# Place matrices and selection products between two picks, and a prologue in another order

## The chip, the cores and the metric

The kernel runs on one core of a Trainium2 chip. Its engines work side by side, each through a queue of its own: PE (TensorE, matrix products), ACT (ScalarE), DVE (VectorE), POOL (GpSimd, which here issues the gathers) and SP (SyncE, which issues plain transfers). They are tied together by semaphores alone. The metric is the device time of one execution in microseconds, the median of several runs.

## What is computed

One layer of a graph network over 6250 nodes of 128 features and 206,250 edges, which come sorted by destination:

```python
h = relu(layernorm(x))
deg = max(count of edges per dst, 1)
edge_weight = (deg[src] * deg[dst]) ** -0.5
edge_msg = relu(edge_attr @ W1e + b1e) @ W2e + b2e
messages = (h[src] + edge_msg) * edge_weight[:, None]
agg = segment_sum(messages, dst)
combined = (1 + gin_eps) * h + agg
out = relu(combined @ W1n + b1n) @ W2n + b2n + h
out = out * rsqrt(mean(out * out) + eps) * rms_w
return x + out
```

## The kernel before

**Prologue.** It loads x, the edge lists and the weights, takes the layer norm (statistics on DVE for the first 28 of 49 node blocks, sums and squares on ACT for the rest), counts degrees with products of 0/1 matrices (`degree_pass`, whose seven comparisons of L550 run over 1632 columns), writes the table of node rows to memory for the gathers, and makes the fp16 table `T16` (high part by ACT at L344, low part by DVE at L631). DVE also splits the biases into bf16 parts (L465 to L483), turns the source numbers into codes (L613 to L621), and copies between types. POOL and SP wait for parts of this.

**The edge loop** (`edge_pass`) goes over 48 steps of 34 tiles of 128 edges, 18 tiles "dense" and 16 "gathered". Python unrolls it: `steps` calls `one(c, u)` for c from -1 to 49 on each engine, so each engine's program is one long list in a fixed order, and c only says which step a piece belongs to. Each step has five phases, p = 0 to 4. In the gathered tiles node rows come by indirect transfers. In the dense tiles they come by products: `pair` on DVE (two instructions at L1268, with one at L1265 for every three pairs) makes 0/1 matrices of the codes, PE counts them up (`count_pair`, L1117, nine per step), ACT copies the counts (`keep_counts`, L1211), and PE multiplies the strip with the node table (`spread_rows`, L1128). The PE order of one phase is: edge products of the phase (L1068), other sums, the odd count, the lookup for the next step (L1082), spread products, the even count.

**The lookup and the picks.** A lookup of phase p puts for each of its four tiles (two in phase 4) a row of 98 scale factors into PSUM; `pick_s` on DVE (L1281) takes one of them per edge, with an accumulator that is read out behind it. The first pick of a lookup waits for the semaphore `looked`; the picks set `s_ready`, which PE's next lookup waits for.

**DVE's order in a phase.** `one` in `pass_vector` issues: the even pair; `turn_low` (L1253) for a later lookup; the helpers of the phase in a row; all picks of the phase; the odd pair. The helpers are: phase 0, two of the `scale_gathered` products (L1309) and before everything `keep_x`; phase 1, `match_dense` (L1274) and `add_windows`; phase 2, the two place matrices (L1338) and three `scale_dense` products (L1296); phase 3, two `scale_dense`, and `match_gathered` behind the picks; phase 4, two `scale_gathered` at the very end. `add_windows` reads two column numbers from memory into registers of DVE's queue (`at`, L1313), waits for PE's windows, and adds them to the accumulator at these columns (L1321, L1323):

```python
base_g, base_d = at(c, 1), at(c, 0)
v.wait_ge(win_d_ps, c + 1)
nc.vector.tensor_tensor(acc[:, bass.ds(base_g, WIN)], ..., win_g, ALU.add).then_inc(added, 1)
v.wait_ge(added, c * 2 + 1)
nc.vector.tensor_tensor(acc[:, bass.ds(base_d, WIN)], ..., win_d, ALU.add).then_inc(added, 1)
```

`encode` (L909 to L917) makes the codes that the pairs compare with; it runs in step -1, one part per phase, between the first lookups. Behind the loop, at step 49, the relative positions are shifted for a possible further pass (L1357, L1358). An epilogue runs the two node products, the norm and the output.

Of the kernel before, what the change touches and what calls it, by code (L numbers as in the profile page):

```python
# [5 lines left out]
F16 = mybir.dt.float16  # L6
# [18 lines left out]
TD, TG = 18, 16  # L25
# [63 lines left out]
def build(nc, t):  # L89
    ctx = ExitStack()  # L90
    with ctx:
# [81 lines left out]
        low_of = take(128 * J // 2).bitcast(BF16).rearrange("p (n j) -> p n j", j=J)  # L173
# [36 lines left out]
        def by_group(a, of_heads):  # L210
# [38 lines left out]
         placed, deg_step, deg_done, zeros_ready, squared, root_ready, summed_x, mean_ready, summed_sq, low_src_ready, low_src_out, s_written, s_turned, s_kept, s_out, stored, scaled, scaled_late, scale_s, high_part, low_part, edges_free, idx_first, low_first,  # L249
# [3 lines left out]
            "placed deg_step deg_done zeros_ready squared root_ready summed_x mean_ready summed_sq low_src_ready low_src_out s_written s_turned s_kept s_out stored_rows scaled_part scaled_late scale_s high_part low_part edges_free idx_first low_first acc_clear dve_done", ctx)  # L253
# [46 lines left out]
        def begin_scalar(act):  # L300
# [34 lines left out]
            for j, (k0, k1) in enumerate(slices):  # L335
# [4 lines left out]
                if k1 * D <= 2 * S * TS:  # L340
                    act.wait_ge(edges_free, 1)
                else:
                    act.wait_ge(low_src_out, 16)
# [68 lines left out]
        def begin_vector(v):  # L412
# [52 lines left out]
            nc.vector.memset(bias_split[:, :, :], 0.0)  # L465
            v.wait_ge(bias_in, 48)
            bias_f, left_f = parts_f[:, 0, :, :], parts_f[:, 1, :, :]
            step(nc.vector.tensor_tensor(bias_f[:, 1, :], bias_f[:, 1, :], b2e_b[0:1, :], ALU.subtract))
            step(nc.vector.tensor_copy(parts[:, :, 0, :], bias_f))
            step(nc.vector.tensor_tensor(left_f, bias_f, parts[:, :, 0, :], ALU.subtract))  # L470
            step(nc.vector.tensor_copy(parts[:, :, 1, :], left_f))
            step(nc.vector.tensor_tensor(left_f, left_f, parts[:, :, 1, :], ALU.subtract))
            nc.vector.tensor_copy(parts[:, :, 2, :], left_f).then_inc(parts_ready, 1)

            top, bits = stat[:, 5, 8:9], stat[:, 5, 9:10]
            step(nc.vector.tensor_reduce(top, b2e_b[:, :], AX.X, ALU.max, apply_absolute_value=True))
            step(nc.vector.tensor_scalar(top, top, 12.0, None, ALU.add))
            step(nc.vector.tensor_scalar(bits.bitcast(I32), top.bitcast(I32), 0x7F800000, None, ALU.bitwise_and))
            step(nc.vector.tensor_copy(top, bits.bitcast(I32)))
            nc.vector.tensor_scalar(stat[:, 5, 11:12], top, float(14 << 23), None, ALU.subtract)  # L480
            step(nc.vector.tensor_scalar(stat[:, 5, 10:11], top, -1.0, float(254 << 23), ALU.mult, ALU.add))
            step(nc.vector.tensor_scalar(stat[:, 5, 10:11], stat[:, 5, 10:11], float(14 << 23), None, ALU.add))
            nc.vector.tensor_copy(x_scale[:, :].bitcast(I32), stat[:, 5, 10:12])  # L483

            def statistics(j):
                v.wait_ge(x_in[j], 16)
                for k in range(*slices[j]):
                    ins = nc.vector.bn_stats(bn[:, k, :], x_sb[:, k, :])
                step(ins)

            def scales():
# [9 lines left out]
                step(nc.vector.tensor_tensor(var, a, var_o, ALU.add))  # L501
                v.wait_ge(summed_sq, 1)
# [36 lines left out]
            def degree_pass(p):  # L539
# [3 lines left out]
                def pass_step(ins):  # L543
                    m[0] += 1
                    ins.then_inc(deg_step, 1)
                    v.wait_ge(deg_step, p * 6 + m[0])

                rel_t = rel.rearrange("p (j t) -> p j t", t=DT)
# [10 lines left out]
                v.wait_ge(placed, p + 1)  # L559
# [49 lines left out]
            v.wait_ge(src_in, 32)  # L609
# [3 lines left out]
            nc.vector.tensor_copy(row_f, row_i)  # L613
            step(nc.vector.tensor_copy(src_d, src_d.bitcast(I32)))
# [6 lines left out]
            step(nc.vector.scalar_tensor_tensor(out=flat[2], in0=flat[1], scalar=-float(NBLK), in1=src_d, op0=ALU.mult, op1=ALU.add))  # L621
            step(nc.vector.tensor_copy(s_parts[:, 0:NBLK], stat[:, 2, :]))
# [319 lines left out]
def edge_pass(nc, t, loop, table, s_kp, low_src, T16, acc, rel_s, rel_d, lo_h, iota_l, hi_f, code, s_parts, off, base_f, base_i,  # L942
# [8 lines left out]
    with ExitStack() as st:  # L951
# [292 lines left out]
        def pass_vector(v):  # L1244
# [31 lines left out]
            def pick_s(c, u, k):  # L1276

                v.wait_ge(looked, look_of(c * UL + k))
                for j in range(2):
                    at_slot, at = slice(2 * k + j, 2 * k + j + 1), (2 * (k % 2) + j) * LK  # L1280
                    ins = nc.vector.scalar_tensor_tensor(  # L1281
                        out=loop.picked[:, at:at + LK], in0=iota_h[:, :], scalar=hi_f[:, column(c), at_slot],
                        in1=look_ps[:, at:at + LK], op0=ALU.is_equal, op1=ALU.mult, accum_out=s_d[:, u, at_slot])
                ins.then_inc(s_ready, 1)
# [49 lines left out]
            def places(c):  # L1334
                if not (isinstance(c, int) and c < 1):
                    v.wait_ge(win_g_ps, c)
                for a, scale in ((1, 1.0 / SCALE_S), (2, 1.0)):
                    nc.vector.tensor_scalar(place[:, a, :], iota[:, :], off[:, a, column(c)].unsqueeze(1) if isinstance(c, int)  # L1338
                                            else off[:, a, column(c)], scale, ALU.is_equal, ALU.mult).then_inc(place_ready, 1)
# [13 lines left out]
            def one(c, u):  # L1353
                for p in range(NPH):
                    last = p == NPH - 1
                    if c == S + 1 and p == 0:
                        nc.vector.tensor_scalar(rel_s[:, :, :], rel_s[:, :, :], float(-W), None, ALU.add)  # L1357
                        step(nc.vector.tensor_scalar(rel_d[:, :, :], rel_d[:, :, :], float(-W), None, ALU.add))  # L1358
                    if live(c - 2) and p == 0:
                        keep_x(c - 2)  # L1360
                    if c == -1 and p < 4:
                        encode(nc, p, code, hi_f, rel_d, loop.scratch, step)
# [20 lines left out]
                    if live(c + 1):  # L1383
# [84 lines left out]
```

## Time and profile before

| | us |
|---|---|
| median of 3 runs (1464.75 to 1468.36) | 1465.59 |
| the profiled execution | 1465.12 |
| its span, first to last instruction | 1463.4 |
| until the first lookup's preparation, about | 93 |
| from the first count product to the last window sum | 1307.4 |
| epilogue, about | 51.6 |
| PE busy over the span | 1134.1 (77%) |
| DVE busy | 980.1 (67%) |
| POOL busy | 788.6 (54%) |
| ACT busy | 712.4 (49%) |

A row of the timeline gives start, length, engine, line, operation, out<-in with shapes, how often, and in brackets the idle time of the engine before it and what ended it. "Remote" there is a signal for which the profile has no record of the instruction that gave it. DVEq is DVE's queue: register reads and waits which take no time of the engine itself. Ends of matrix products are modelled.

### The profile page before, as it was taken

The page shows a single profiled execution, that of the slowest core. Times are in us where ns is not written, and L with a number is a line of the kernel's source. Part 1 is how long each engine was busy: PE and PEld are TensorE (multiplying, and loading weights), DVE is VectorE, ACT ScalarE, POOL GpSimd, SP SyncE. Part 2 cuts the span into 40 slices and gives each one's busy share as a digit, 9 for nine tenths or more (in the row PEclk, how much of TensorE's full clock was granted, in tenths as well). Part 3 has the DMA queues.
Part 4 walks back from the last instruction along what each step waited for, and adds up shares of the span by engine and source line. Part 5 has one row for each costly group of instructions (what it writes and reads, how often), then busy time and mean ns, then how long its engine had stood idle before and what let it go on. Part 6 is the DMA issues. An engine that isn't in the chain of part 4 may idle for free. (4 is left out here: it accounts for less than half of the span.)

```text
span 1463.4 us, 33990 instructions
## 1 busy us (share of the span) xinstructions
PE 1134.1 (77%) x12051; PEld 867.8 (59%) x12051; DVE 980.1 (67%) x4067; ACT 712.4 (49%) x1313; POOL 788.6 (54%) x790
## 2 busy tenths in 40 slices
PE   0517788888887877888878888887887888888886
PEld 0515566666656666666656666666666665567664
DVE  6896576566666666666656666676665766666638
ACT  7545444454444444444444444454454444444525
POOL 1154656556656555556546556545555555555435
PEclk9999999999999999989989999999999999999998
DMA  5053333433433333333333333333334334333155
GB/s 186 23 213 95 110 100 100 120 91 99 121 102 92 115 102 100 107 101 102 107 99 98 107 101 99 107 97 104 102 97 109 97 97 119 101 87 101 36 210 177
DMA packets 60613, 158.37 MB, mean 108 GB/s; under 512 B 16819, under 2 KB 24550, under 8 KB 60064
## 3 DMA queue, kind: packets, MB, share of 16 engines
q1 hardware_dynamic: 35504, 103.53, 21.8%
q0 software_dynamic: 23936, 49.45, 14.4%
q10 hardware_dynamic: 1008, 3.21, 0.6%
q8 instruction: 100, 1.64, 0.5%
q14 instruction: 65, 0.53, 0.1%
HBM read 149.43 MB, written 6.69 MB: 107 GB/s over the span
## 5 line engine op out<-in xcount | busy, mean ns | idle before, releaser
L1042 POOL DMA_INDIRECT arena<-node_rows,idx x748 | 745.5, 997 | 562.3 <-issue 187.2
L1211 ACT ACTIVATE arena<-bank 128x686 f16<-128x686 f32 x432 | 392.9, 909 | 486.7 <-PE bank L1117 384.0
L1281 DVE SCALAR_TENSOR_TENSOR arena<-iota_h,hi_f,bank 128x98 f32<-128x98 f32 x864 | 223.7, 313 | 425.3 <-PE bank L1082 245.9
L1117 PE MATMUL bank<-arena 128*128 128x343 f16 x864 | 229.5, 348 | 202.3 <-ACT arena L1211 128.2
L1128 PE MATMUL bank<-t_words,arena 128*126 128x256 f16 x2352 | 321.8, 285 | 7.8 <-DVE arena L1331 3.6
L1203 ACT ACTIVATE arena<-bank 128x512 f32<-128x512 f32 (+1 forms) x432 | 226.2, 571 | 199.6 <-remote 141.0
L1268 DVE TENSOR_SCALAR arena<-iota_c,code 128x343 f16<-128x343 f16 x864 | 303.2, 424 | 1.0 <-PE bank L1117 1.0
L1128 PEld LDWEIGHTS bank<-t_words,arena 128*126 128x126 f16 x2352 | 269.8, 144 | 14.5 <-issue 13.7
L1117 PEld LDWEIGHTS bank<-arena 128*128 128x128 f16 x864 | 81.0, 132 | 272.9 <-issue 263.1
L1068 PE MATMUL bank<-w1e,arena 64*128 64x128 f32 x3264 | 236.7, 283 | 1.3 <-issue 1.2
L1068 PEld LDWEIGHTS bank<-w1e,arena 64*128 64x128 f32 x3264 | 230.5, 199 | 4.2 <-issue 0.3
L1107 PE MATMUL bank<-arena 128*32 128x256 f32 x1536 | 115.1, 384 | 13.5 <-issue 11.6
L1253 DVE TENSOR_SCALAR arena<-arena,part_f 128x516 f16<-128x516 f16 (+1 forms) x240 | 104.8, 437 | 0.8 <-DVE t_words L631 0.6
L1082 PE MATMUL bank<-s_parts,arena 128*128 128x98 f16 x864 | 81.4, 215 | 30.2 <-DVE arena L1253 22.3
L1082 PEld LDWEIGHTS bank<-s_parts,arena 128*128 128x128 f16 x864 | 62.3, 101 | 66.5 <-DVE arena L1253 22.8
L1095 PE MATMUL bank<-arena 128*32 128x128 f32 x1728 | 92.4, 348 | 6.6 <-issue 6.6
L1107 PEld LDWEIGHTS bank<-arena 128*32 128x32 f32 x1536 | 57.1, 109 | 55.7 <-issue 34.7
L1062 PE MATMUL bank<-bias_split,ones_bf 64*128 64x512 bf16 (+2 forms) x480 | 88.8, 366 | 0.2 <-issue 0.2
L1095 PEld LDWEIGHTS bank<-arena 128*32 128x32 f32 x1728 | 69.4, 139 | 21.7 <-issue 14.2
L1265 DVE TENSOR_TENSOR arena<-lo_h,iota_l 128x768 f16<-128x768 f16 x144 | 79.2, 550 | 1.9 <-PE bank L1117 1.9
L1296 DVE TENSOR_TENSOR arena<-arena 128x128 f32<-128x128 f16 (+1 forms) x240 | 72.6, 353 | 0.0
L1281 DVE DVE_READ_ACCUMULATOR arena<-iota_h,hi_f,bank 128x1 f32 x864 | 71.9, 83 | 0.0
(200 smaller groups left out, 856.9 us busy)
## 6 DMA issues: line engine op xcount, KB each, us to landing
arena<-low_src SPq DMA_DIRECT2D x50, 588.0 KB, 7.8
arena<-in_attr SPq DMA_DIRECT2D x48, 512.0 KB
arena<-in_attr SPq DMA_DIRECT2D x48, 448.0 KB
arena<-node_rows,idx POOLq DMA_INDIRECT x748
arena<-in_attr SPq DMA_DIRECT2D x48, 128.0 KB
node_rows<-arena SPq DMA_DIRECT2D x1, 3160.5 KB, 8.9
arena<-in_x ACTq DMA_DIRECT2D x7, 448.0 KB, 11.0
arena<-in_x SPq DMA_DIRECT2D x6, 512.0 KB, 13.8
```

The costliest lines, as they stand in the source:

```text
L1042: nc.gpsimd.indirect_dma_start(out=edge_rows[:, u, j, 0:ROW], out_offset=None, in_=table, in_offset=bass.IndirectOffsetOnAxis(ap=idx[:, c, ...
L1068: mm = nc.tensor.matmul(z_bank[:, at:at + D], attr[rowsof, u, pair, :], w1e[rowsof, :], start=False, stop=j == len(pairs) - 1)
L1082: mm = nc.tensor.matmul(look_ps[:, at:at + LK], low_t[:, (c * NPH + p) % RL, nth * 128:(nth + 1) * 128], s_parts[:, :], start=True, stop=True)
L1095: mm = nc.tensor.matmul(sum_d_ps[g * GW:(g + 1) * GW, :], sel_d[:, first + g, :], r_d[:, first + g, :], start=k == 0, stop=k == UD - 1 - g ...
L1107: mm = nc.tensor.matmul(sum_g_ps[g * GW:(g + 1) * GW, :], sel_g[:, first + g, :], edge_rows[:, u, first + g, 1:XW], start=i == 0, stop=i = ...
L1117: mm = nc.tensor.matmul(pair_bank[:, j * 512:j * 512 + CW], low_oh[:, (u + 2 * p // LB) % 2, :, 2 * p % LB + j], code_oh[:, p % PB, j, :, ...
L1128: mm = nc.tensor.matmul(x_sum[0:XC, 0:2 * D], strip[:, u, k, :], T16[:, k, :], start=k == 0, stop=k == NBLK - 1)
L1203: nc.scalar.activation(out.rearrange("p (j o) d -> p o j d", o=2), z[:, :, j0:j0 + n // 2, :], ACT.Relu).then_inc(r_ready, 1)
L1211: nc.scalar.activation(strip[:, u, :, 2 * p * W:2 * p * W + 2 * W].rearrange("p k (t w) -> p t k w", t=2), pair_bank[:, :].rearrange("p (t ...
L1253: nc.vector.tensor_scalar(low_t[:, (c * NPH + p) % RL, 0:LOW_ROWS * run].rearrange("p (a r) -> p a r", a=LOW_ROWS), low_b[:, u, LOW_AT[p]: ...
L1268: ins = nc.vector.tensor_scalar(code_oh[:, p % PB, j, :, 0:W], iota_c[:, :].rearrange("p (k w) -> p k w", w=W), code[:, column(c), 2 * p + ...
L1281: ins = nc.vector.scalar_tensor_tensor(out=loop.picked[:, at:at + LK], in0=iota_h[:, :], scalar=hi_f[:, column(c), at_slot], in1=look_ps[: ...
```

## The change

In the loop, the helpers of a phase no longer stand in a row ahead of the picks: each stands ahead of one pick, `pick_s` makes one pick at a time, and the wait for the lookup stays with the first pick. One `scale_dense` goes from phase 2 to phase 3, `match_gathered` from behind the picks of phase 3 to ahead of its last, and the two `scale_gathered` of phase 4 from behind the odd pair to ahead of the two picks. The shift for a further pass goes from step 49 to step 48, with a coding behind it.

In the prologue, the bias work goes behind the first half of the norm's statistics; the comparisons of the degree pass read a new fp16 copy of the positions; two conversions to float go from DVE to ACT; ACT's copies of the table wait for `edges_free` in all cases; the coding goes from step -1 of the loop to the end of the prologue, with other scratch space.

```diff
@@ prologue
+        low_words = take(128 * J // 2)
+        rel_16 = low_words[:, 0:S * TS // 2].bitcast(F16)
...
+            act.wait_ge(src_in, 32)
+            for b in (src_row, src_d):
+                nc.scalar.activation(b, b.bitcast(I32), ACT.Copy).then_inc(src_real, 1)
             root(stat[:, 1, :], deg[:, :], 2)
...
-            nc.vector.memset(bias_split[:, :, :], 0.0)
...
                 step(nc.vector.tensor_tensor(var, a, var_o, ALU.add))
+                bias_parts()
                 v.wait_ge(summed_sq, 1)
...
-                rel_t = rel.rearrange("p (j t) -> p j t", t=DT)
+                v.wait_ge(placed, p + 1)
+                pass_step(nc.vector.tensor_copy(rel_16, rel))
+                rel_t = rel_16.rearrange("p (j t) -> p j t", t=DT)
...
-            nc.vector.tensor_copy(row_f, row_i)
-            step(nc.vector.tensor_copy(src_d, src_d.bitcast(I32)))
...
+            for part in range(4):
+                encode(nc, part, code, hi_f, rel_d, steps_of(low_words[:, 0:S * TD], TD), step)
@@ pass_vector
-            def pick_s(c, u, k):
-                v.wait_ge(looked, look_of(c * UL + k))
-                for j in range(2):
+            def pick_s(c, u, k, j):
+                if j == 0:
+                    v.wait_ge(looked, look_of(c * UL + k))
...
-            def places(c):
-                if not (isinstance(c, int) and c < 1):
+            def place_at(c, a):
+                if a == 1 and not (isinstance(c, int) and c < 1):
                     v.wait_ge(win_g_ps, c)
...
-                    if live(c - 1) and p == 0:
-                        scale_gathered(c - 1, 1 - u, 2)
-                        scale_gathered(c - 1, 1 - u, 3)
-                    if live(c) and p == 1:
-                        match_dense(c)
-                    if live(c - 2) and p == 1:
-                        add_windows(c - 2)
-                    if live(c - 1) and p == 2:
-                        places(c - 1)
-                    if live(c) and p in (2, 3):
-                        for j in (range(0, 3) if p == 2 else range(3, UD)):
-                            scale_dense(c, u, j)
-                    if live(c + 1):
-                        for k in range(LOOKS[p], LOOKS[p + 1]):
-                            pick_s(c + 1, 1 - u, k)
-                    if live(c) and p == 3:
-                        match_gathered(c)
+                    for i in range(2 * (LOOKS[p + 1] - LOOKS[p])):
+                        if live(c - 1) and p == 0 and i < 2:
+                            scale_gathered(c - 1, 1 - u, 2 + i)
+                        if live(c) and p == 1 and i == 0:
+                            match_dense(c)
+                        if live(c - 2) and p == 1 and i == 1:
+                            add_windows(c - 2)
+                        if live(c - 1) and p == 2 and i < 2:
+                            place_at(c - 1, 1 + i)
+                        if live(c) and p == 2 and i >= 2:
+                            scale_dense(c, u, i - 2)
+                        if live(c) and p == 3 and i < 3:
+                            scale_dense(c, u, 2 + i)
+                        if live(c) and p == 3 and i == 3:
+                            match_gathered(c)
+                        if live(c) and last:
+                            scale_gathered(c, u, i)
+                        if live(c + 1):
+                            pick_s(c + 1, 1 - u, LOOKS[p] + i // 2, i % 2)
+                    if c == S and p == 0:
+                        nc.vector.tensor_scalar(rel_s[:, :, :], rel_s[:, :, :], float(-W), None, ALU.add)
+                        step(nc.vector.tensor_scalar(rel_d[:, :, :], rel_d[:, :, :], float(-W), None, ALU.add))
+                        for part in range(4):
+                            encode(nc, part, code, hi_f, rel_d, loop.scratch, step)
...
-                    if live(c) and last:
-                        scale_gathered(c, u, 0)
-                        scale_gathered(c, u, 1)
```

## Rows read from the trace of the kernel before

**Rows 1.** Busy time by stretch: bounds, PE, PEld, DVE, ACT, POOL, clock, DMA.

```profile
104.40:1411.80 1307.40, 1073.11 (x11646) 823.36 (x11646) 855.59 (x3756) 623.25 (x1008) 726.80 (x733) 0.94 0.36 101
```

**Rows 2.** Groups by line: busy, mean ns of one | idle before, by releaser.

```profile
L1117 PE MATMUL bank<-arena 128*128 128x343 f16 x864 | 229.5, 348 | 202.3 <-ACT arena L1211 128.2 <-issue 72.4 <-DVE arena L1268 0.7
...
L1281 DVE SCALAR_TENSOR_TENSOR arena<-iota_h,hi_f,bank 128x98 f32<-128x98 f32 x864 | 223.7, 313 | 425.3 <-PE bank L1082 245.9 <-remote 179.0
```

**Rows 3.** Timeline of DVE, phases 1 and 4 of one step.

```profile
899.95 0.28 DVE L1321 TENSOR_TENSOR acc<-acc,bank 128x128 f32 x1
900.37 0.29 DVE L1323 TENSOR_TENSOR acc<-acc,bank 128x128 f32 x1
901.54 0.32 DVE L1281 SCALAR_TENSOR_TENSOR arena<-iota_h,hi_f,bank 128x98 f32<-128x98 f32 x1 [0.89 <-PE bank L1082]
...
902.50 0.73 DVE L1268 TENSOR_SCALAR arena<-iota_c,code 128x343 f16<-128x343 f16 x2
...
918.06 0.32 DVE L1281 SCALAR_TENSOR_TENSOR arena<-iota_h,hi_f,bank 128x98 f32<-128x98 f32 x1 [3.70 <-remote]
```

**Rows 4.** Timeline of PE, the same step: counts 0, 5 and the next 0.

```profile
891.54 0.49 PE L1117 MATMUL bank<-arena 128*128 128x343 f16 x2
...
904.13 0.51 PE L1117 MATMUL bank<-arena 128*128 128x343 f16 x2 [0.15 <-ACT arena L1211]
...
918.48 0.50 PE L1117 MATMUL bank<-arena 128*128 128x343 f16 x2
```

**Rows 5.** DVE's queue, 890 to 902 us: ns min/median/max, first and last start.

```profile
L1313 DVEq TENSOR_LOAD <-base_i x2: 298/302/306, 897.1 to 897.8; - x2
...
L1321 DVEq FUSED_REGOPS  x1: 52/52/52, 898.5 to 898.5; - x1
```

**Rows 6.** DVE's queue, 914 to 918.6 us: waits of the `scale_gathered` of phase 4.

```profile
L1308 DVEq EVENT_SEMAPHORE  x2: 49/50/50, 918.1 to 918.2; - x2
```

**Rows 7.** Timeline of PE in two other steps.

```profile
782.34 0.49 PE L1117 MATMUL bank<-arena 128*128 128x343 f16 x2
...
795.68 0.51 PE L1117 MATMUL bank<-arena 128*128 128x343 f16 x2 [0.15 <-ACT arena L1211]
...
809.19 0.50 PE L1117 MATMUL bank<-arena 128*128 128x343 f16 x2
...
865.53 0.50 PE L1117 MATMUL bank<-arena 128*128 128x343 f16 x2
...
878.87 3.02 PE L1128 MATMUL bank<-t_words,arena 128*126 128x256 f16 x14
```

**Rows 8.** Timeline of DVE in the prologue and at the end of the loop.

```profile
17.05 0.48 DVE L465 MEMSET bias_split<- 128x512 uint32 x1
...
20.82 5.91 DVE L488 BATCH_NORM_STATS2 bn<-arena 128x6 f32<-128x128 f32 x28
...
35.26 0.19 DVE L503 TENSOR_SCALAR stat<-stat 128x49 f32<-128x49 f32 x1 [3.69 <-ACT arena L314]
...
39.30 6.52 DVE L550 TENSOR_SCALAR arena<-t_words 128x1632 bf16<-128x1632 f32 x7 [0.88 <-issue]
...
78.31 0.62 DVE L613 CAST t_words<-t_words 128x882 f32<-128x882 int32 x1
...
85.24 7.09 DVE L631 TENSOR_TENSOR t_words<-arena,t_words 128x896 f16<-128x896 f32 x7
...
98.78 1.12 DVE L915 SCALAR_TENSOR_TENSOR code<-code,arena 128x864 f32<-128x864 f32 x1
...
1406.02 0.29 DVE L1321 TENSOR_TENSOR acc<-acc,bank 128x128 f32 x1 [6.13 <-PE bank L1154]
...
1407.04 0.58 DVE L1357 TENSOR_SCALAR rel_s<-rel_s 128x1632 int16<-128x1632 int16 x1
```

**Rows 9.** Timeline of ACT: the root of the degrees.

```profile
68.77 0.24 ACT L320 ACTIVATE stat<-deg 128x49 f32<-128x49 f32 x1 [11.35 <-DVE deg L581]
```

**Rows 10.** Timeline of PE: the second lookup of the opening.

```profile
96.52 0.48 PE L1082 MATMUL bank<-s_parts,arena 128*128 128x98 f16 x4 [2.52 <-DVE arena L1281]
```

More of the change, by code:

```diff
@@ L463, in begin_vector @@
             ins.then_inc(found, 1)
-            nc.vector.memset(bias_split[:, :, :], 0.0)
[L466 to L483, printed above, removed]
             def statistics(j):
@@ L489, in statistics, with bias_parts @@
                 step(ins)
+            def bias_parts():
+                nc.vector.memset(bias_split[:, :, :], 0.0)
+                v.wait_ge(bias_in, 48)
+                bias_f, left_f = parts_f[:, 0, :, :], parts_f[:, 1, :, :]
+                step(nc.vector.tensor_tensor(bias_f[:, 1, :], bias_f[:, 1, :], b2e_b[0:1, :], ALU.subtract))
+                step(nc.vector.tensor_copy(parts[:, :, 0, :], bias_f))
+                step(nc.vector.tensor_tensor(left_f, bias_f, parts[:, :, 0, :], ALU.subtract))
+                step(nc.vector.tensor_copy(parts[:, :, 1, :], left_f))
+                step(nc.vector.tensor_tensor(left_f, left_f, parts[:, :, 1, :], ALU.subtract))
+                nc.vector.tensor_copy(parts[:, :, 2, :], left_f).then_inc(parts_ready, 1)
+                top, bits = stat[:, 5, 8:9], stat[:, 5, 9:10]
+                step(nc.vector.tensor_reduce(top, b2e_b[:, :], AX.X, ALU.max, apply_absolute_value=True))
+                step(nc.vector.tensor_scalar(top, top, 12.0, None, ALU.add))
+                step(nc.vector.tensor_scalar(bits.bitcast(I32), top.bitcast(I32), 0x7F800000, None, ALU.bitwise_and))
+                step(nc.vector.tensor_copy(top, bits.bitcast(I32)))
+                nc.vector.tensor_scalar(stat[:, 5, 11:12], top, float(14 << 23), None, ALU.subtract)
+                step(nc.vector.tensor_scalar(stat[:, 5, 10:11], top, -1.0, float(254 << 23), ALU.mult, ALU.add))
+                step(nc.vector.tensor_scalar(stat[:, 5, 10:11], stat[:, 5, 10:11], float(14 << 23), None, ALU.add))
+                nc.vector.tensor_copy(x_scale[:, :].bitcast(I32), stat[:, 5, 10:12])
             def scales():
@@ L1274, in match @@
                 return nc.vector.tensor_tensor(to, here.unsqueeze(1).broadcast_to((128, GW, n)), iota_r[:, :, 0:n], ALU.is_equal)
-            def pick_s(c, u, k):
-                v.wait_ge(looked, look_of(c * UL + k))
-                for j in range(2):
[L1280 to L1284, printed above, removed]
+            def pick_s(c, u, k, j):
+                if j == 0:
+                    v.wait_ge(looked, look_of(c * UL + k))
+                at_slot, at = slice(2 * k + j, 2 * k + j + 1), (2 * (k % 2) + j) * LK
+                ins = nc.vector.scalar_tensor_tensor(
+                    out=loop.picked[:, at:at + LK], in0=iota_h[:, :], scalar=hi_f[:, column(c), at_slot],
+                    in1=look_ps[:, at:at + LK], op0=ALU.is_equal, op1=ALU.mult, accum_out=s_d[:, u, at_slot])
+                if j == 1:
+                    ins.then_inc(s_ready, 1)
             def match_dense(c):
@@ L1332, in keep_x @@
                                         ALU.add).then_inc(x_ready, 1)
-            def places(c):
-                if not (isinstance(c, int) and c < 1):
+            def place_at(c, a):
+                if a == 1 and not (isinstance(c, int) and c < 1):
                     v.wait_ge(win_g_ps, c)
-                for a, scale in ((1, 1.0 / SCALE_S), (2, 1.0)):
-                    nc.vector.tensor_scalar(place[:, a, :], iota[:, :], off[:, a, column(c)].unsqueeze(1) if isinstance(c, int)
-                                            else off[:, a, column(c)], scale, ALU.is_equal, ALU.mult).then_inc(place_ready, 1)
+                nc.vector.tensor_scalar(place[:, a, :], iota[:, :], off[:, a, column(c)].unsqueeze(1) if isinstance(c, int)
+                                        else off[:, a, column(c)], (None, 1.0 / SCALE_S, 1.0)[a], ALU.is_equal, ALU.mult).then_inc(place_ready, 1)
             n = [0]
```

21 lines of the change are left out of this document (7 added, 14 removed).

## The prediction

> **What bounds the kernel now.** I read the time by stages first. The edge loop, from the first product of counts to the last window sum, takes 1307.40 of the 1463.4 us and holds PE busy for 1073.11 us of it, DVE for 855.59 [rows 1]; a step is about 27 us and there are 48. PE is the busiest engine, yet not a full one, so the second view is who waits for whom. PE's largest wait stands before the count products of L1117: 202.3 us, of which ACT's copy of the product before ended 128.2 and DVE only 0.7 [rows 2]. DVE in turn sits idle 425.3 us before the picks of L1281, always for PE's lookup [rows 2]. So DVE is a server with spare time: it prepares ahead, waits for the lookup of a phase, picks, and prepares again. What the reader is to look for is not how much DVE does, but what it does before a lookup lands (free) and what after it (seen by PE if PE comes to need it).
>
> Third view, one step in order of time. In phase 1 DVE adds the two windows at 899.95 and 900.37, then waits 0.89 us for the lookup, makes four picks from 901.54 on, and starts the pair of code matrices at 902.50, which takes 0.73 [rows 3]. So the matrices are ready at 903.23, and PE takes them in the count product at 904.13 [rows 4]: 0.90 us of cover. I call that product count 5.
>
> **The change, part by part.** *Loop, order.* The same DVE instructions run, and a pick still costs 0.24 us ((902.50 - 901.54) / 4, [rows 3]). The next instruction starts where the pick leaves off in either order, so the mixing itself saves nothing. What changes is the side of the wait on which work stands. Of each phase's helpers only the first stays ahead of the wait for the lookup; the others now follow the first pick. In phases 0, 2, 3 and 4 these are products and place matrices of 0.2 to 0.3 us each, at most three behind a wait, and the next lookup or count comes later than that; phase 2 even gets one product less, since phase 3 takes it. I cost them at nothing. Their cover is DVE's own idle time before the picks, 3.70 us in the phase at 918.06 [rows 3]; where it fails, 0.3 us a step would show, 13 us in all, and that is in the upper end of the range.
>
> Phase 1 is different. Its helpers are the match (0.4 us, still ahead) and `add_windows`, which now stands between pick 0 and pick 1. It reads two base columns from memory into registers, and those reads are work of DVE's queue, not of its engine. They run from 897.1 to 898.5, 1.4 us, in this step [rows 5], hidden now because the queue has run ahead: the add they serve starts only at 899.95. In the new order they stand behind a pick that waits for a semaphore. The queue doesn't pass a waiting pick: the event waits of L1308, which come six instructions behind the pick of 918.06, start at 918.1 although that pick had waited 3.70 us and what they wait for is set a phase or more earlier in the program [rows 3, 6]. So after pick 0 come 1.4 us of reads, of which 0.24 lie beside the pick, then 0.42 from the first add to the second and up to 0.29 for the second [rows 3]: 1.16 + 0.42 + 0.25 = 1.8 us before pick 1 may start. Queued behind are three picks, the matrices for count 5 and all of phase 2's preparation. The matrices come at 905.0 instead of 903.23, count 5 waits 0.9 us longer, in 45 steps (2 to 46): 40 us if all of it stays. Bounds: 0 (the reads pass the pick) and 1.8 less 0.90.
>
> *How much of it stays.* The trace has a natural experiment. The step that starts at 891.54 comes to count 5 after 12.59 us and lasts 26.94 (to 918.48) [rows 4]. The step at 782.34 comes to it after 13.34 and lasts 26.85 [rows 7]. Being 0.75 us late there cost nothing: PE's later waits in phases 3 and 4 took it up. 21 of 45 steps have the early form, 9 the late one; for those that are late already there is less left, and the delay is now 0.9 in all. I keep a third of it, 0.3 us a step, 45 x 0.3 = 13.5 us; the ends are 0 and 0.9.
>
> *Opening.* DVE is the path until 92.3 us (85.24 + 7.09) with few gaps [rows 8]. (a) The bias work of 17.05 to 20.82, 3.77 us, moves into the 3.69 us in which DVE waits for ACT's squares at 35.26; all ahead of it, the statistics that start those squares among it, comes 3.7 us sooner, so the gap moves with it: -3.6. SP's 12 small loads that take the biases on come as much later; they and the index load queued behind them are wanted only when the loop starts. (b) Two conversions to float of 0.62 us go to ACT, which is idle 11.35 us before its root at 68.77 [rows 9]: -1.2 on DVE. (c) The seven comparisons of L550 over 1632 columns, 6.52 us in f32, read an fp16 copy: a TENSOR_SCALAR of 1632 two-byte columns took 0.58 at L1357, a four-byte one 0.93 at L550. So 7 x 0.35 saved less a copy of about 0.93: -1.5, or +0.9 if the odd runs of 17 of the output stop the faster rate. (d) The codes, three passes like the 1.12 us at 98.78 and two like the 0.62 at 78.31, 4.6 us, move ahead of L631 at 85.24: +4.6; they leave the first five lookups, where PE waits for DVE (2.52 us at 96.52 [rows 10]): -3.3, as some round trip between the lookup and the pick then shows in their place. Sum: -3.6 - 1.2 - 1.5 + 4.6 - 3.3 = -5.0, between -2.4 and -6 [rows 8].
>
> *End.* At step 48 the shift (0.58 and one like it) and a second coding, 5.8 us, go where DVE idles 6.13 us before the add of 1406.02 [rows 8]: 0, and 0.5 if that idle time is shorter.
>
> **Sum.** The profiled execution took 1465.12 us, with 1463.4 of span. -5.0 + 13.5 + 0.5 = +9.0, so 1474.1 there; the median of the runs is 0.5 above it: 1474.5.
>
> **The rivals.** *B, nothing is taken up*: each 0.9 us stays, since count 5 stands in the one queue that all later products go through. 45 x 0.9 - 5 = +36, 1501. Against it stand the two steps of [rows 4, 7]. *C, not slower: the reads pass the waiting pick.* Then the loop is as it was and only the opening remains: 1465.6 - 5 = 1460. It decides at the sequence in phase 1: if the reads start before the lookup lands, the delay is 0.42 + 0.25 us and the 0.90 covers it. Against it stands [rows 6]; for it, that what I read there is about event waits, not reads. The Trainium skill (Perfetto Trace Analysis, the section on the per-instruction lifecycle) has an instruction of this engine pushed into a wait queue, after which the sequencer decodes the next one while the semaphores are still open. By that rule C is the outcome, about 1460; the starts in [rows 6] do not agree with it. *D, faster: the added gap changes the form of the step.* Twelve steps are like that of 865.53: the 14 spread products right behind count 5 drag on for 3.02 us, and yet the step ends after 26.01, the shortest of the three forms [rows 7, 4], since a later wait is gone. If the gap before count 5 draws most of the other 33 steps into that form, 0.7 us each, the loop loses 23: 1465.6 - 23 - 5 = 1437. Nothing in the trace says that the gap would do so.
>
> **How the numbers follow.** Forecast 0.45, its own range 1464 to 1486; B 0.20; C 0.20; D 0.15. About 0.3% (4.4 us) is what a measurement of this kernel tells from no change, so the bounds are 1461.2 and 1470. Slower: 0.33 of the forecast and all of B, 0.53. Same: 0.10 and 0.08 of C, 0.18. Faster: 0.02, 0.12 of C, 0.15 of D, 0.29. The range 1449 to 1504 leaves out most of D and the top of B.
>
> **What would show it.** Right: in phase 1 the first add starts 1.3 to 1.5 us after pick 0, the register reads start with or after pick 0, and L1117 has a wait for DVE's L1268 of some 0.5 to 1 us a step in place of 0.7 us in all. The statistics start at 17 us, the codes stand before L631, the first lookups follow each other at under 2 us. Wrong: reads that start before pick 0 (C), a loop longer by all that DVE causes (B), or a loop whose L1117 waits shrank (D). A slower opening would refute (a) to (d), above all L550 at 0.93 still.

## The result, and the profile after

The changed kernel takes 1481.64 us (median of 10 runs, 1474.42 to 1488.29) against 1465.95 for the kernel before (10 runs, 1459.11 to 1470.27): a ratio of 1.0106, interval 1.0082 to 1.013. That is 15.7 us slower, where the forecast was 9.0. The profiled execution took 1472.84 us, less than any of the ten, with a span of 1471.1, 7.7 above that of before. Where those 7.7 us lie follows from four views.

The stretch from the first count product to the last step's end, in the columns of [rows 1]:

```profile
99.37:1419.50 1320.13, 1041.14 (x11646) 797.93 (x11646) 864.11 (x3761) 626.94 (x1008) 715.46 (x733) 0.97 0.36 100
```

It starts 5.0 us sooner (99.37 for 104.40) and is 12.7 us longer (1320.13 for 1307.40); the sum is the 7.7. PE is busy 32 us less in it and its granted clock rose from 0.94 to 0.97 [rows 1], so the added time is waiting.

The waits of PE, and the largest wait of DVE that is not one for a lookup (total us, times, longest):

```profile
PE bank L1126 <- ACT arena L1220: 169.7, 96, 3.3
PE bank L1126 <- DVE arena L1277: 54.7, 81, 1.5
...
PE bank L1126 <- issue: 20.9, 30, 1.2
...
DVE acc L1331 <- issue: 53.1, 46, 1.8
```

The count products (L1117 before, L1126 now) waited 0.7 us for DVE's matrices [rows 2] and wait 54.7 now, 47.3 of it before count 5. DVE itself stands still for 53.1 us ahead of the first window add, 46 times. Where that is, the timeline of DVE shows (start, length; in brackets the idle time before), for the opening, phase 1 of one step, and the end of the loop:

```profile
17.09 5.90 DVE L472 BATCH_NORM_STATS2 bn<-arena 128x6 f32<-128x128 f32 x28
...
28.59 0.48 DVE L477 MEMSET bias_split<- 128x512 uint32 x1 [0.17 <-DVE stat L507]
...
33.58 0.47 DVE L522 RECIPROCAL stat<-stat 128x49 f32<-128x49 f32 x1 [1.04 <-ACT stat L322]
...
36.14 1.01 DVE L556 CAST arena<-t_words 128x1632 f16<-128x1632 f32 x1 [0.89 <-issue]
37.19 3.69 DVE L559 TENSOR_SCALAR arena<-arena 128x1632 bf16<-128x1632 f16 x7
...
77.91 0.61 DVE L918 TENSOR_SCALAR arena<-rel_d 128x864 f32<-128x864 f32 x1
...
83.24 7.09 DVE L640 TENSOR_TENSOR t_words<-arena,t_words 128x896 f16<-128x896 f32 x7
...
901.57 0.32 DVE L1290 SCALAR_TENSOR_TENSOR arena<-iota_h,hi_f,bank 128x98 f32<-128x98 f32 x1 [3.21 <-PE bank L1091]
901.81 0.08 DVE L1290 DVE_READ_ACCUMULATOR arena<-iota_h,hi_f,bank 128x1 f32 x1
903.00 0.29 DVE L1331 TENSOR_TENSOR acc<-acc,bank 128x128 f32 x1 [1.11 <-issue]
903.42 0.29 DVE L1333 TENSOR_TENSOR acc<-acc,bank 128x128 f32 x1
903.63 0.31 DVE L1290 SCALAR_TENSOR_TENSOR arena<-iota_h,hi_f,bank 128x98 f32<-128x98 f32 x1
...
904.34 0.73 DVE L1277 TENSOR_SCALAR arena<-iota_c,code 128x343 f16<-128x343 f16 x2
...
1414.63 0.29 DVE L1331 TENSOR_TENSOR acc<-acc,bank 128x128 f32 x1 [1.82 <-issue]
```

The reader is to look at 901.57: the lookup has landed, the first pick runs, and then nothing for 1.11 us. The queue's own rows for that time (ns min/median/max, first and last start) say what it does:

```profile
L1323 DVEq TENSOR_LOAD <-base_i x2: 298/299/300, 901.6 to 902.2; - x2
L1323 DVEq FUSED_REGOPS  x2: 190/190/190, 901.9 to 902.5; - x2
L1323 DVEq SEQ_ASSERT  x2: 23/23/23, 902.1 to 902.8; - x2
```

It reads the two columns, from 901.6 on, just behind the pick that had waited. The first add stands 1.43 us behind the pick (median of 45 steps 1.45), the second pick 2.06. On PE the same step reads (counts 0, 5, next 0):

```profile
890.98 0.50 PE L1126 MATMUL bank<-arena 128*128 128x343 f16 x2
...
905.12 0.54 PE L1126 MATMUL bank<-arena 128*128 128x343 f16 x2 [1.24 <-DVE arena L1277]
...
918.78 0.50 PE L1126 MATMUL bank<-arena 128*128 128x343 f16 x2
```

This step has count 5 later than most, at 14.14. Over 46 steps the median time from count 0 to count 5 (start of the weight load to start of the weight load) goes from 12.68 to 13.61 us, 0.93 later. The mean step goes from 27.11 to 27.35 in these two profiles.

### The profile page after: what moved, and what is told of

The parts are those of the page before. It is cut to its first block and busy times, and to the rows that moved or that the text cites. A ratio compares the mean times of both kernels' runs of the same rounds, so it can differ in the third digit from the quotient of the medians.

```text
span 1471.1 us, 33992 instructions
## 1 busy us (share of the span) xinstructions
PE 1102.2 (75%) x12051; PEld 842.4 (57%) x12051; DVE 985.6 (67%) x4071; ACT 717.8 (49%) x1315; POOL 777.3 (53%) x790
## 3 DMA queue, kind: packets, MB, share of 16 engines
q10 hardware_dynamic: 1008, 3.21, 0.6%
## 5 line engine op out<-in xcount | busy, mean ns | idle before, releaser
L1051 POOL DMA_INDIRECT arena<-node_rows,idx x748 | 734.2, 981 | 586.1 <-PE bank L1126 176.2
L1220 ACT ACTIVATE arena<-bank 128x686 f16<-128x686 f32 x432 | 392.8, 909 | 513.3 <-PE bank L1126 418.7
L1290 DVE SCALAR_TENSOR_TENSOR arena<-iota_h,hi_f,bank 128x98 f32<-128x98 f32 x864 | 253.4, 311 | 383.2 <-PE bank L1091 197.5
L1126 PE MATMUL bank<-arena 128*128 128x343 f16 x864 | 230.4, 349 | 245.8 <-ACT arena L1220 169.7
L1212 ACT ACTIVATE arena<-bank 128x512 f32<-128x512 f32 (+1 forms) x432 | 226.1, 571 | 182.7 <-remote 129.2
L1137 PEld LDWEIGHTS bank<-t_words,arena 128*126 128x126 f16 x2352 | 261.1, 140 | 24.9 <-issue 24.0
L1126 PEld LDWEIGHTS bank<-arena 128*128 128x128 f16 x864 | 81.1, 133 | 318.5 <-issue 238.6
L1077 PE MATMUL bank<-w1e,arena 64*128 64x128 f32 x3264 | 234.0, 281 | 2.2 <-issue 2.2
L1077 PEld LDWEIGHTS bank<-w1e,arena 64*128 64x128 f32 x3264 | 228.5, 197 | 5.6 <-issue 1.5
L1116 PE MATMUL bank<-arena 128*32 128x256 f32 x1536 | 100.1, 382 | 7.3 <-issue 7.1
L1306 DVE TENSOR_TENSOR arena<-arena 128x128 f32<-128x128 f16 (+1 forms) x240 | 84.4, 353 | 0.1
L1104 PE MATMUL bank<-arena 128*32 128x128 f32 x1728 | 77.1, 298 | 9.0 <-issue 9.0
L1116 PEld LDWEIGHTS bank<-arena 128*32 128x32 f32 x1536 | 54.6, 109 | 37.4 <-issue 14.3
L1319 DVE TENSOR_TENSOR arena<-arena 128x128 f32<-128x128 f16 x192 | 72.7, 380 | 0.2
```

Source lines behind the costliest of these rows:

```text
L1051: nc.gpsimd.indirect_dma_start(out=edge_rows[:, u, j, 0:ROW], out_offset=None, in_=table, in_offset=bass.IndirectOffsetOnAxis(ap=idx[:, c, ...
L1077: mm = nc.tensor.matmul(z_bank[:, at:at + D], attr[rowsof, u, pair, :], w1e[rowsof, :], start=False, stop=j == len(pairs) - 1)
L1116: mm = nc.tensor.matmul(sum_g_ps[g * GW:(g + 1) * GW, :], sel_g[:, first + g, :], edge_rows[:, u, first + g, 1:XW], start=i == 0, stop=i = ...
L1126: mm = nc.tensor.matmul(pair_bank[:, j * 512:j * 512 + CW], low_oh[:, (u + 2 * p // LB) % 2, :, 2 * p % LB + j], code_oh[:, p % PB, j, :, ...
L1137: mm = nc.tensor.matmul(x_sum[0:XC, 0:2 * D], strip[:, u, k, :], T16[:, k, :], start=k == 0, stop=k == NBLK - 1)
L1212: nc.scalar.activation(out.rearrange("p (j o) d -> p o j d", o=2), z[:, :, j0:j0 + n // 2, :], ACT.Relu).then_inc(r_ready, 1)
```

## The experiments

The runs went to several chips. On two of them the kernel before takes 1507 to 1508 us (1508 below), on the others 1466 to 1469 (1466 below), so each ratio is to the kernel before on the same chip, and times are compared only where that one agrees.

| run | order of DVE's helpers | opening | before, us | this, us | ratio (interval) |
|---|---|---|---|---|---|
| first comparison | changed kernel | changed | 1465.95 | 1481.64 | 1.0106 (1.0082 to 1.013) |
| e1 | changed, adds ahead | changed | 1507.97 | 1476.28 | 0.9776 (0.9744 to 0.9809) |
| e2 | changed, reads ahead | changed | 1507.97 | 1484.24 | 0.9845 (0.9808 to 0.9882) |
| e3 | all in rows | changed | 1507.97 | 1503.54 | 0.9955 (0.993 to 0.9979) |
| e4 | rows, adds between | before | 1507.97 | 1520.38 | 1.0074 (1.0044 to 1.0104) |
| e5 | changed kernel | changed | 1507.31 | 1492.77 | 0.9911 (0.9879 to 0.9943) |
| e6 | changed, adds ahead | changed | 1507.31 | 1475.80 | 0.9793 (0.9766 to 0.982) |
| e7 | mixed in phases 3, 4 | changed | 1507.31 | 1494.52 | 0.9914 (0.9884 to 0.9945) |
| e8 | mixed in phases 0, 2 | changed | 1507.31 | 1464.30 | 0.9709 (0.9682 to 0.9736) |
| e9 | mixed in phase 2 | changed | 1465.79 | 1454.93 | 0.9932 (0.9907 to 0.9956) |
| e10 | rows, late pair | changed | 1465.79 | 1472.69 | 1.0044 (1.0014 to 1.0074) |
| e12 | rows, later pair | changed | 1469.43 | 1472.27 | 1.0028 (1.0007 to 1.0049) |

**e1: the adds ahead of the waiting pick.**

```diff
-                        if live(c - 2) and p == 1 and i == 1:
+                        if live(c - 2) and p == 1 and i == 0:
                             add_windows(c - 2)
```

> The changed kernel with one edit: add_windows of phase 1 stands ahead of the first pick again (its register reads and both adds); everything else stays between picks. Theory 1 (the reads and adds behind the waiting pick are all of the loop's loss): the opening's gain of 5.0 us is left alone, so 0.9966 of the kernel before, about 1461 us; the PE wait of L1126 for DVE's pairs of L1277 falls from 54.7 us to under 5. Rival (mixing the other helpers with the picks costs as well, by later lookups): the wait for L1277 falls just so, but the time stays at 1470 us or more. Rival (the loss isn't from phase 1 at all): about 1481 us.

PE's wait for the pairs falls from 54.7 us to this, as the mechanism asks:

```profile
PE bank L1126 <- DVE arena L1277: 1.1, 3, 0.7
```

But the time fell below all three expectations, 31.7 us under the kernel before where 5 were looked for. So the reads are not all: the other helpers' new places gain here.

**e2: the reads alone ahead.**

```diff
...
+                        if live(c - 2) and p == 1 and i == 0:
+                            bases = at(c - 2, 1), at(c - 2, 0)
                         if live(c - 2) and p == 1 and i == 1:
-                            add_windows(c - 2)
+                            add_windows(c - 2, *bases)
```

> The changed kernel with the two register reads alone put ahead of the first pick of phase 1; the two adds stay between pick 0 and pick 1. Theory 1: the first add then follows pick 0 at 0.24 us instead of 1.44, so pick 1 starts 0.9 us after pick 0 instead of 2.07 and the pair for count 5 is ready about 0.2 us before it is wanted: count 5 stands as early as before, 0.9966 to 0.998 of the kernel before, 1461 to 1463 us. Rival (the adds on the engine matter as much as the reads): half of the loss of the loop stays, about 1471 us.

The timeline of DVE in phase 1 does what was expected: the hole behind the pick is gone, and the second pick stands 0.87 us behind the first.

```profile
901.01 0.32 DVE L1290 SCALAR_TENSOR_TENSOR arena<-iota_h,hi_f,bank 128x98 f32<-128x98 f32 x1 [2.76 <-PE bank L1091]
...
901.25 0.28 DVE L1330 TENSOR_TENSOR acc<-acc,bank 128x128 f32 x1
901.67 0.29 DVE L1332 TENSOR_TENSOR acc<-acc,bank 128x128 f32 x1
901.88 0.31 DVE L1290 SCALAR_TENSOR_TENSOR arena<-iota_h,hi_f,bank 128x98 f32<-128x98 f32 x1
```

So the hole of 1.1 us was the reads and nothing else. The time, 1484.24, is again below what was expected, but 8 us above e1 on the same chip (the intervals just meet, at 0.981): the adds, with 0.63 us of delay that the cover should have taken, may cost something too. PE's wait for the pairs is down to 1.8 us here, so where these 8 us arise is open. Against the 17.0 us that adds and reads cost together (e5 less e6, below) they are about half, so the expectation's rival, that half of the loss stays with the adds, is not excluded.

**e3: all helpers in rows again, behind the changed opening.**

```diff
-                    for i in range(2 * (LOOKS[p + 1] - LOOKS[p])):
-                        if live(c - 1) and p == 0 and i < 2:
-                            scale_gathered(c - 1, 1 - u, 2 + i)
...
+                    if live(c - 1) and p == 0:
+                        scale_gathered(c - 1, 1 - u, 2)
+                        scale_gathered(c - 1, 1 - u, 3)
...
```

> The changed prologue with DVE's loop order of the kernel before (helpers in a row ahead of the picks; the shift and the coding for a further pass stay at step 48). Theory 1: 5.0 us less than the kernel before, 0.9966, about 1461 us, and within 0.2% of the kernel with add_windows ahead. Rival (the mixing of the other helpers by itself gains or loses): this kernel differs from the one with add_windows ahead by 0.3% or more. Rival (an earlier start of the loop is given back in it): about 1466 us.

The opening gains 4.4 to 6.8 us (medians, and ratio), as forecast. But e1 on the same chip is 27 us quicker. The first rival holds: the mixing by itself changes the loop.

**e4: the kernel before with the adds between the first two picks.**

```diff
...
                 for j in range(2):
+                    if j == 1 and between is not None:
+                        add_windows(between)
...
-                    if live(c - 2) and p == 1:
-                        add_windows(c - 2)
...
```

> The kernel before with one edit: add_windows stands between the first and the second pick of phase 1, all else as it was. Theory 1: the whole loss of the loop in the changed kernel, 15.7 + 5.0 = 20.7 us, so 1487 us or 1.014 of the kernel before, and a wait of PE's L1117 for DVE's pairs of some 50 us. Rival (all the moved helpers share the loss): 1.003 to 1.008, 1470 to 1478 us.

It loses 12.4 us, and the wait is there:

```profile
PE bank L1117 <- DVE arena L1268: 59.5, 69, 1.6
```

So this one move makes the kernel before slower, by 0.28 us a step (12.4 / 45). Theory 1 had 1.014, which lies outside the interval. The time is in the rival's range; its reason, that the other helpers share the loss, fits those of phases 3 and 4 at most (e6 less e8, below), while those of 0 and 2 gain.

**e5 and e6: the changed kernel as it is, and e1's edit of it, side by side.**

> The changed kernel itself, beside the next three on one chip. If the other helpers' mixing gains here what the pair of runs before this showed (0.9776 against 0.9955) and the register reads cost the 1.0 us a step of count 5 in full, it stands 3% above the kernel with add_windows ahead, so at 1.007 of the kernel before. If the reads cost what the kernel before showed (1.0074, 12.4 us), it stands at 0.986 of the kernel before. If the gain of the mixing belongs to one kind of chip alone, it is at 1.0106 as in the first comparison.

> The kernel with add_windows ahead of the first pick, again, beside the changed kernel. Theory (mixing the other helpers gains, the reads lose): under 0.985 of the kernel before, and under the changed kernel by the price of the reads, 0.45 to 0.9 us a step (20 to 40 us). Rival (its 0.9776 came from that chip): 0.9955 to 1.0.

The adds and reads between picks cost 1492.77 - 1475.80 = 17.0 us, 0.38 a step of the 0.93 by which count 5 is late, and a little under the 20 to 40 expected. And the sign of the whole change is another on this chip: 0.9911, faster.

**e7 and e8: which of the other phases.** The helpers of the phases not named stand in rows ahead of the picks (phase 1 always); e8 and e9 differ from this in the list of phases, and in that their third selection product stays in phase 2 (in e7 it goes to phase 3, as in the changed kernel):

```diff
-                    for i in range(2 * (LOOKS[p + 1] - LOOKS[p])):
+                    mixed = p in (3, 4)
+                    row = range(2 * (LOOKS[p + 1] - LOOKS[p]))
+                    for i in row:
+                        here = range(i, i + 1) if mixed else row if i == 0 else ()
...
```

> The changed prologue; helpers between picks in phases 3 and 4 alone (with the third selection product moved to phase 3), in a row ahead of the picks in 0, 1 and 2. In the traces the stretches of half clock behind the wait before count 8 fall from 29 (row order) to 9 (mixed order) in the loop. Theory: that change of phases 3 and 4 carries the gain, so this kernel is within 0.4% of the one with add_windows ahead. Rival (phases 0 and 2 carry it): this kernel is at 0.9955 of the kernel before.

> The changed prologue; helpers between picks in phases 0 and 2 alone, in a row in 1, 3 and 4. Theory (phases 3 and 4 carry the gain): 0.9955 of the kernel before, as the row order gave. Rival (phases 0 and 2 carry it, the picks of the lookup coming 0.6 us earlier): within 0.4% of the kernel with add_windows ahead.

The theory of the traces falls: phases 0 and 2 carry the gain, 0.9709, which is more than the rival's 0.4% below the kernel with the adds ahead. Mixing 3 and 4 on top of them takes 11.5 us back (e6 less e8; the third selection product, which e6 has in phase 3, is part of this difference). In the traces PE's waits before count 8 sum to 120.6 us in e3 and 20.6 in e8, while those before count 7 grow from 7.8 to 54.8. Along with the time goes the clock. The loops of e3 and e8, in the columns of [rows 1]:

```profile
98.62:1448.67 1350.05, 1086.88 (x11646) 844.09 (x11646) 860.58 (x3761) 625.61 (x1008) 714.60 (x733) 0.92 0.33 98
```

```profile
99.19:1410.75 1311.56, 1064.03 (x11646) 804.26 (x11646) 862.03 (x3761) 621.61 (x1008) 706.46 (x733) 0.98 0.36 101
```

In e3 PE falls to the lower of its two levels 52 times in the loop, 34 of them later than 21 us into a step, behind the wait before count 8; in e8 18 times, 4 of them there. The lower clock of e3 can be a cause of its longer loop or follow from its waits; no run separates the two.

**e9 and e10: phase 2 alone, and a late pair without mixing.** The last edge product of phase 3 (L1077), count 7 and count 8 follow each other on PE, and ACT must take both products in between. e9 mixes phase 2; e10 puts the same helpers, all but the first, behind the four picks (against e3):

```diff
                         place_at(c - 1, 1)
-                        place_at(c - 1, 2)
-                    if live(c) and p in (2, 3):
-                        for j in (range(0, 3) if p == 2 else range(3, UD)):
+                    if live(c) and p == 3:
+                        for j in range(3, UD):
                             scale_dense(c, u, j)
...
                             pick_s(c + 1, 1 - u, k, 1)
+                    if live(c - 1) and p == 2:
+                        place_at(c - 1, 2)
+                    if live(c) and p == 2:
+                        for j in range(0, 3):
+                            scale_dense(c, u, j)
```

> The changed prologue; helpers between picks in phase 2 alone, in a row in all others. In the kernel with phases 0 and 2 mixed (0.9709), count 7 came 1.5 to 2.2 us behind the last edge product of phase 3 in 30 of 44 steps, and ACT got that product's signal 1.9 us behind it; in the row order count 7 came 0.6 us behind it and the signal 4.0 us. Theory (the four helpers behind the waiting pick hold count 7 back, and the signal then comes earlier): phase 2 alone gives the gain, 0.968 to 0.974 of the kernel before. Rival (phase 0 carries it): 0.9955.

> The changed prologue and the row order, but in phase 2 the second place matrix and the three selection products stand behind all four picks, ahead of the pair for count 7: nothing stands between two picks, and the pair is as late as in the mixed order. Theory (a held-back count 7 is the cause, not the mixing): within 0.4% of the kernel with phase 2 mixed, 0.968 to 0.976 of the kernel before. Rival (what helps is that helpers and picks alternate): 0.9955. Rival (picks that come 1.1 us earlier than in the mixed order help further): 0.965 or less.

Phase 2 alone gives 0.9932 where the kernel before takes 1466: 10.9 us (6.4 to 13.6 by the interval), of which the opening has 5, if it gains here what it gained in the first pair of profiles. The theory's 0.968 to 0.974 is missed, and the rival's 0.9955 lies just inside the interval; both were worked out on chips of 1508, and phase 0 alone was not run. The late pair gives 1.0044, so its theory falls too: where these four helpers stand is worth 17.8 us on one chip (e10 less e9). Two steps of e9 on PE and ACT (PE: count 6, edge products, count 7, count 8; ACT: L1220 takes count 6, L1212 the edge products) show two forms of one step:

```profile
597.11 0.50 PE L1126 MATMUL bank<-arena 128*128 128x343 f16 x2
...
597.76 1.06 PE L1077 MATMUL bank<-w1e,arena 64*128 64x128 f32 x16
600.45 0.51 PE L1126 MATMUL bank<-arena 128*128 128x343 f16 x2 [1.63 <-ACT arena L1220]
...
602.51 0.50 PE L1126 MATMUL bank<-arena 128*128 128x343 f16 x2
...
650.01 0.50 PE L1126 MATMUL bank<-arena 128*128 128x343 f16 x2
...
650.67 1.05 PE L1077 MATMUL bank<-w1e,arena 64*128 64x128 f32 x16
652.62 0.51 PE L1126 MATMUL bank<-arena 128*128 128x343 f16 x2 [0.89 <-ACT arena L1220]
...
657.25 0.51 PE L1126 MATMUL bank<-arena 128*128 128x343 f16 x2 [2.41 <-ACT arena L1220]
```

```profile
599.40 0.90 ACT L1220 ACTIVATE arena<-bank 128x686 f16<-128x686 f32 x1 [2.78 <-remote]
600.27 1.09 ACT L1212 ACTIVATE arena<-bank 128x512 f32<-128x512 f32 x2
...
651.57 0.91 ACT L1220 ACTIVATE arena<-bank 128x686 f16<-128x686 f32 x1 [2.05 <-PE bank L1126]
655.22 1.09 ACT L1212 ACTIVATE arena<-bank 128x512 f32<-128x512 f32 x2 [2.75 <-remote]
```

ACT takes count 6 and then the edge products in both, and count 7 waits for ACT's copy of count 6. In the first, ACT gets count 6 2.29 us after it began (599.40 - 597.11), and the edge products are there as soon as that copy is done: count 8 comes 4.75 us after they began. In the second, ACT gets count 6 after 1.56 us, but then waits 2.75 us for the edge products, and count 8 comes after 6.58. In e9, 20 of 44 steps have the first form (mean 26.61 us) and 17 the second (27.46); in e8 30 have the first; in e10 none has, and 32 have the second. So e9's gain over e10 goes with this form of the step. I took count 7's lateness for its cause, with e10 falling just short of it: count 7 stands 1.2 us behind the edge products there, 1.9 in the first form.

**e12: the pair later still.** To e10:

```diff
-                    if live(c) and p == 3:
-                        for j in range(3, UD):
-                            scale_dense(c, u, j)
...
-                        for j in range(0, 3):
+                        for j in range(0, UD):
```

> As the kernel with the late pair, but all five selection products of the dense tiles (the two of phase 3 too) stand behind the picks of phase 2 and ahead of the pair for count 7: nothing stands between two picks, and the pair is 0.55 us later still. There, and in the kernel with phase 2 mixed, a count 7 that came 1.0 to 1.5 us behind the last edge product of phase 3 was followed by a signal to ACT at 3.89 us and a step of 27.5 us; one at 1.5 to 2.2 us by a signal at 1.8 us and a step of 26.6 us. Theory (the lateness of count 7 decides, with a threshold near 1.5 us, whatever makes it late): most steps have the signal at 1.8 to 1.9 us, and the time is 12 us or more below the late pair's: 0.993 of the kernel before or less where that one takes 1466 us, 0.98 or less where it takes 1508 us. Rival (it is the alternation of helpers and picks): 1.004 or more where the kernel before takes 1466 us, 0.9955 or more where it takes 1508 us.

The theory falls as far as the pair goes. The time is 1.0028, and the rival's 1.004 lies inside its interval (1.0007 to 1.0049). 0.55 us more work on DVE did not move count 7 (still 1.0 to 1.5 us behind the edge products in 24 steps, none later), since it is ACT's take of count 6 that holds it: by the medians count 7 starts 0.14 us after that copy ends, in e8, e9, e10 and e12 alike, and 0.73 or more after the pair is done. So count 7's own lateness was not varied. Lateness of the pair is not what brings the better form; helpers between the picks of phase 2 do. Why ACT then gets count 6 some 0.7 us later and the edge products some 2 us sooner is open and was not tried.

**e11: the kernel before, profiled on another chip.**

> The kernel before itself, for its profile on this chip. Theory: if its time is near 1508 us, ACT gets the signal of phase 3's last edge product 4.0 us behind it (3.15 in the first profile, 1465 us), and the wait before count 8 is longer by as much. Rival: the longer time is spread over all phases.

It took 1468.98 us there, so this is the 1466 us kind of chip again, and its theory was not tried. With e3 the comparison can be made in part: in the row order ACT takes the edge products of phase 3 a median of 3.15 us behind the start of PE's last weight load for them in the first profile of before and in e11, and 4.02 in e3, on the chip of 1508. The difference, 0.87 us in 46 steps, would be 40 us of the 42 between the chips. But this delay does not go with the time elsewhere: it is 3.89 in e10, on a chip of 1466, at 1472.69 us, and 2.54 in e4, on the chip of 1508, at 1520.38. So where the 42 us lie is not shown, and the cause on the chip itself was not found. The whole run's granted clock of the kernel before differs little between the kinds, 0.926 to 0.946 in the runs beside e1 and e5 and 0.937 to 0.954 in those beside e9 and e12.

## Why the prediction was right, and where not

**The bound and the mechanism in phase 1: right.** The reads start with the pick, as [rows 6] let expect; the first add stands 1.45 behind it (1.3 to 1.5 forecast), the second pick 2.06 (pick 1 was to stand 0.24 + 1.8 = 2.04 behind pick 0), count 5 is 0.93 later (0.9 forecast), and PE waits 54.7 us for the pairs, 1.2 a step, a little over the 0.5 to 1 named. Rival C, at 0.20, is out: the pick of 901.57 had waited 3.21 us, and the reads start at 901.6, with it. By the rule of the Trainium skill (Perfetto Trace Analysis, the section on the per-instruction lifecycle), that the sequencer decodes on while an instruction waits, the reads would have started before the lookup landed; here they do not. e1 and e2 show that these reads are the hole.

**How much of it stays: right in size, where it was run.** A third was kept, 13.5 us. e4 gives 12.4 and e5 less e6 gives 17.0, both on chips of 1508; on the kind of chip of the forecast this term was not measured by itself. Rival B, all of it, 40 us, is out by both. The two steps on which the third rested show that lateness can be taken up, not how much.

**The opening: right, -5.0 in the profile and -5.0 forecast.** Its parts, each against [rows 8]: the statistics start at 17.09, the bias work runs at 28.59 in the former gap, and the stage of the comparisons starts at 36.14 for 39.30, 3.2 gained of 3.6. Copy and comparisons take 1.01 + 3.69 = 4.70 for 6.52, 1.8 gained of 1.5. L640 starts at 83.24 for 85.24, with the codes (from 77.91) ahead of it, and the lookups behind it take 99.37 - 90.33 = 9.04 us where they took 12.07, 3.0 of 3.3. One bound was added up wrongly: with the slow comparisons of (c) the sum is -2.6, not -2.4.

**The end: right.** The add at 1414.63 stands 1.82 behind the moved coding, the reads again; PE's wait before the last turn of the sums grows from 0.55 to 0.78 us, within the 0.5 allowed.

**The step that failed: "the mixing itself saves nothing", with the helpers of phases 0, 2, 3 and 4 at nothing.** They change the loop in both directions. Phases 0 and 2 gain 37 us where the kernel before takes 1508 (e8 against e3, 0.9709 for 0.9955, two chips of the same base); phase 2 alone some 6, between 1 and 9, where it takes 1466 (e9 less the opening); phases 3 and 4 on top of 0 and 2 lose 11.5 where it takes 1508 (e6 less e8). For the chips of 1466 the pieces add up roughly: -5 of the opening, -6, and, borrowed from the other chips, +11.5 and +17.0 make +17.5, against +15.7 measured. Phase 0 is missing in this sum, and nothing shows that the borrowed terms have the same size there. As far as it holds, the forecast's nearness is in part luck: two terms that it did not have, a gain of 6 and a loss of 11.5, cancel in part on that kind of chip. On the other kind the same change is faster, 0.9911, outside "slower" altogether. What it assumed, that DVE with idle time before a lookup can reorder its helpers freely, is the fault: with helpers between the picks of phase 2, ACT gets count 6 later and the edge products sooner in 20 of 44 steps of e9, and in none of e10, where the same helpers stand behind the picks. How DVE's order does this to PE's signals stays open. Rival D had the form of the step as its mechanism, at 0.15, but tied it to count 5, and the move that makes count 5 late costs 17.0 us (e5 less e6). In the step of [rows 7] its slow spread products go with PE's lower clock level: the granted clock was 0.54 from 878.90 to 881.80, and the 14 products take 3.02 us there, 1.71 in 34 of the other steps.

**The best version.** Phase 2 mixed alone beats both kernels: 0.9932 (0.9907 to 0.9956) where the kernel before takes 1466, against 1.0106 for the changed one. With phase 0 mixed too it is 0.9709 where the kernel before takes 1508, against 0.9911. Neither was run on the other's kind of chip.

## What to carry to other kernels

Work that belongs to an engine's queue, here two column reads into registers, was hidden ahead of a semaphore wait [rows 5] and left 1.1 us of idle engine behind it; before moving a helper past a wait, look for its register reads in the queue's rows and not in the engine's. A total that agrees is no proof of the terms: undo the parts one phase at a time, and on the kind of chip where the total was taken, for here losses of 11.5 and 17.0 us and gains of 5 and 37 lie behind a change of -14.5 on one chip, and the same change is +15.7 on another. And where steps come in a few forms, compare how many steps have each, on more than one chip, before a per cent is called a gain.

## What was not expected of the hardware

One program takes 1466 us on some chips and 1508 on others, with a spread of under 17 us on each, and a change to it has the ratio 1.0106 on the one kind and 0.9911 on the other. PE's signals reach ACT at a few distances: in e9, of 44 steps, 20 have ACT get count 6, after a wait, 2.25 to 2.33 us after that product began, and 17 others 1.52 to 1.57; in these 17 it starts on phase 3's edge products, again after a wait, 3.87 to 3.93 us behind the start of their last weight load. And e8, which waits less before count 8, has the higher granted clock in the loop, 0.98 against 0.92 in e3, although e8's PE does the same work in 38 us less.
